# Six re-orderings in a five-stage transformer kernel: scores, biases, gates, Gelu buffers, query eviction, C products

**Profiler page.** One profiled execution on the slowest core, in us unless ns is written; L12 is line 12 of the kernel. 1 busy time (PEld: TensorE's weight loads), 2 busy tenths in 40 slices (PEclk: granted clock), 3 DMA queues, 4 the chain that ended last, 5 costly groups with the idle time before them and its releaser, 6 DMA issues.

```text
span 2737.3 us, 37853 instructions
## 1 busy us (share of the span) xinstructions
PE 2349.8 (86%) x14178; PEld 1309.6 (48%) x14226; DVE 1784.4 (65%) x2357; ACT 1731.4 (63%) x3437; POOL 1076.9 (39%) x833
## 2 busy tenths in 40 slices
PE   4887989889888798988988889898898878989889
PEld 2554545552455454554255445455425544545542
DVE  4577979663457696965345769796534577878643
ACT  2446959468355695946834569694574457777657
POOL 0001949433200293942410039394150005848515
PEclk9999999999899999999989989998999999989899
DMA  6000101004100010100400001010040000001013
GB/s 199 9 1 16 47 17 47 9 9 112 32 9 1 16 47 16 47 8 9 124 21 9 1 24 39 24 39 9 14 122 10 1 1 32 31 32 39 1 34 102
DMA packets 45856, 92.95 MB, mean 34 GB/s; under 512 B 9687, under 2 KB 27486, under 8 KB 45662
## 3 DMA queue, kind: packets, MB, share of 16 engines
q1 hardware_dynamic: 43486, 88.30, 10.4%
q10 hardware_dynamic: 2176, 2.10, 0.2%
HBM read 86.97 MB, written 3.41 MB: 33 GB/s over the span
## 4 chain that ended last, share of the span: by engine, by line
PE 53%; DVE 14%; issue 14%; ACT 11%; POOL 7%; DMA 1%; SPq 1%; DVEq 0%; POOLq 0%; ACTq 0%
PE ps L1520 16%; PE ps L1514 8%; POOL region L510 5%; ACT region L597 4%; PE ps L1333 4%; PE ps L1350 4%; PE ps L1246 4%; DVE region L896 3%; PE ps L1365 3%; PE ps L1274 2%; PE ps L1238 2%; DVE stats L844 1%; PE ps L1467 1%; PE ps L1233 1%; DVE region L905 1%
## 5 line engine op out<-in xcount | busy, mean ns | idle before, releaser
L455 POOL TENSOR_TENSOR rstd<-var_eps,minus_half 128x2 f32<-128x2 f32 x56 | 41.9, 748 | 873.9 <-DVE var_eps L855 759.3
L1514 PEld LDWEIGHTS ps<-ident,region 128*128 128x128 f32 x1920 | 247.5, 145 | 285.5 <-issue 216.7
L699 ACT ACTIVATE region<-region,small 128x510 f32<-128x510 f32 x512 | 368.3, 719 | 21.8 <-DVE xT L1122 9.2
L597 ACT ACTIVATE region<-ps,region 128x256 f32<-128x256 f32 (+1 forms) x512 | 221.7, 446 | 197.1 <-DVE region L896 197.1
L707 ACT ACTIVATE region<-region 128x512 f32<-128x512 f32 x480 | 338.1, 707 | 0.6 <-PE ps L1514 0.2
L495 POOL TENSOR_TENSOR region<-region 128x512 f32<-128x512 f32 x256 | 324.1, 1277 | 18.1 <-DVE region L1122 11.3
L1122 DVE TENSOR_TENSOR_SCAN region<-region,ps 128x512 f32<-128x512 f32 x256 | 312.4, 1220 | 21.2 <-ACT region L699 3.5
L1514 PE MATMUL ps<-ident,region 128*128 128x128 f32 x1920 | 296.7, 279 | 31.8 <-ACT region L707 31.8
L746 ACT ACTIVATE region<-ps,small 128x1024 f32<-128x1024 f32 x256 | 271.2, 1110 | 62.2 <-PE ps L1552 62.2
L1350 PE MATMUL ps<-ident,region 128*128 128x128 f32 x1408 | 212.3, 297 | 106.7 <-ACT region L597 60.4
L1520 PE MATMUL ps<-region,ident 128*128 128x512 f32 x512 | 270.3, 613 | 0.0
(11 more groups left out here) (217 smaller groups left out, 4259.8 us busy)
## 6 DMA issues: line engine op xcount, KB each, us to landing
region<-c_dram SPq DMA_DIRECT2D x64, 512.0 KB, 3.7
region<-gates_dram SPq DMA_DIRECT2D x256, 128.0 KB, 2.8
ctx_in<-in_ctx SPq DMA_DIRECT2D x8, 256.0 KB, 3.4
x_in<-in_x SPq DMA_DIRECT2D x8, 256.0 KB, 3.0
w_in<-in_inT SPq DMA_DIRECT2D x2, 1024.0 KB, 8.3
mask_in<-in_mask SPq DMA_DIRECT2D x8, 256.0 KB, 3.0
side<-in_side SPq DMA_DIRECT2D x8, 256.0 KB, 2.9
out<-x ACTq DMA_DIRECT2D x8, 256.0 KB, 2.3
```

Source lines behind the costliest of these rows:

```text
L597: ins = actv.activation(probs[g % 2][:, i, 0:w], src, ACT.Exp, bias=neg_max[:, tt, h:h + 1], accum_out=row_sum[:, tt, h:h + 1])
L699: actv.activation(dA[:, p % 2, :].rearrange("p (g t) -> p g t", g=PAIR)[:, :, 1:], delta[:, m, :].rearrange("p (g t) -> p g t", g=PAIR)[:, ...
L1514: ins = pe.transpose(ps[:, BU_BANK + q % 4, of(0, tt)], buT[n % 2][:, tt, m * P:(m + 1) * P], ident[:])
```

**Old kernel.**

| what | value |
|---|---|
| median of 3 runs | 2736.89 us (2731.68 to 2741.64) |
| profiled execution, its time | 2739.06 us |
| its span | 2737.3 us |
| granted TensorE clock, mean | 0.947 |
| busy PE, DVE, ACT, POOL | 86%, 65%, 63%, 39% |
| chain that ended last: PE, DVE, issue, ACT, POOL | 53%, 14%, 14%, 11%, 7% |

**Computes.**

```python
x = x + attention(layernorm(x))                      # n = 0: 16 heads of 16, causal
x = x + cross_attention(ctx, layernorm(x))           # n = 1: with bv, bo; window mask
x = x + conv_mlp(layernorm(x))
for i in range(2):                                   # Mamba layers
    h = h + mamba_block(rmsnorm(h, norm_w[i]), ...)
#   step: h = dA * h + (d_t * u_t) * B_t;  y = sum over n of h * C_t   (16 states n, 512 channels)
x = x + cross_attention(layernorm(x), ctx, script_mask, mask)   # n = 2: scores * script_mask, then mask
# mixture of 16 experts, 8 heads of 32 features per token, the two best experts kept
hmid = gelu(einsum('td,edi->tei', t, W1) + b1)
eo = einsum('tei,eio->teo', hmid, W2) + b2
out = (eo of the two best experts * their softmax weights).sum() ; x = x + out @ Wo + bo
```

**Patch.**

1. Attentions 0 and 1: scores are issued two groups ahead, and VectorE copies transposes out two groups behind its maxima (one and one before).
2. Biases: in the setup each bias is split into three bf16 parts, laid on three partitions by a mask, and enters PSUM as a three-row bf16 matmul.
3. Mixture: gates are turned after the sixth up pair, down matmuls begin at the eighth pair and go two per pair until they are two behind (five before), and eight Gelu buffers take the place of six. The turn's end is signalled ahead of TensorE's last filler matmuls.
4. Attention 2: the second query tile is evicted ahead of the first exponentials.
5. Mamba: GpSimd multiplies two pieces by C in one instruction; the sum runs six pieces behind.

```diff
-LAG = 5
+LAG = 6
-DOWN_LAG = 5
+DOWN_LAG, GATES_AT = 7, 5
 HMIDS = DOWN_LAG + 1
...
-                    for p in range(PIECES):
-                        n, m = p // DT, p % DT
+                    for pair in range(PIECES // 2):
+                        n, m = 2 * pair // DT, 2 * pair % DT
...
-                        pool.wait_ge(sem["h_ready"], l * PIECES + p + 1)
-                        pool.tensor_tensor(h_of[p % HB], h_of[p % HB], c_bc[n // NC % 2][:, n % NC, :], ALU.mult)\
-                            .then_inc(sem["hc_ready"], 1)
+                        pool.wait_ge(sem["h_ready"], l * PIECES + 2 * pair + 2)
+                        both = h_pairs[pair % (HB // 2)]
+                        c_n = c_bc[n // NC % 2][:, n % NC:n % NC + 1, :].to_broadcast([P, 2, TOK])
+                        pool.tensor_tensor(both, both, c_n, ALU.mult).then_inc(sem["hc_ready"], 2)
...
+                        if g == 0 and n == 2:
+                            query(n, 1)
                         actv.wait_ge(sem["max_ready"], GROUPS * n + g + 1)
...
-                        if g == 0:
+                        if g == 0 and n < 2:
                             query(n, 1)
...
-                            if g >= 1:
-                                evacuate(g - 1)
+                            if g >= 2:
+                                evacuate(g - 2)
...
-                    pe.matmul(bank.rearrange("p (t d) -> p t d", t=2), ones[b0:b0 + 1, :],
-                              bias_rows[b0:b0 + 1, i // 4:i // 4 + 1, :].to_broadcast([1, 2, D]), start=True, stop=False)
+                    pe.matmul(bank.rearrange("p (t d) -> p t d", t=2), ones_bf[b0:b0 + 3, :],
+                              bias_parts[b0:b0 + 3, i // 4:i // 4 + 1, :].to_broadcast([3, 2, D]), start=True, stop=False)
...
-                    ahead = 3 if n == 2 else 1
+                    ahead = 3 if n == 2 else 2
...
-                    for v in range(PAIRS_E + DOWN_LAG):
-                        if v < PAIRS_E:
-                            up_e(v)
-                        if v < DOWN_LAG:
+                    done = 0
+                    for v in range(PAIRS_E):
+                        up_e(v)
+                        if v < GATES_AT:
                             keep_busy(6, DOWN_BANK)
-                        if v == DOWN_LAG + 1:
+                        if v == GATES_AT:
                             pe.wait_ge(sem["gates_ready"], 1)
                             for tt in range(TT):
                                 ins = pe.transpose(ps[:, DOWN_BANK + 1, of(0, tt)], gates[:, tt, :], ident[:])
                             ins.then_inc(sem["gatesT_ps"], 1)
+                            keep_busy(8, DOWN_BANK)
+                        if v == DOWN_LAG:
+                            keep_busy(8, DOWN_BANK)
                             pe.wait_ge(sem["gatesT_sb"], 1)
-                            keep_busy(24, DOWN_BANK + 1)
-                        if v >= DOWN_LAG:
-                            down_e(v - DOWN_LAG)
+                        due = min(v - 1, 2 * (v - DOWN_LAG) + 2) if v >= DOWN_LAG else 0
+                        while done < due:
+                            down_e(done)
+                            done += 1
+                    while done < PAIRS_E:
+                        down_e(done)
+                        done += 1
...
+                pe.nop().then_inc(sem["turn_ended"], 1)
                 keep_busy(14, 5)
-                end_turn(pe, turn)
+                pe.wait_ge(sem["turn_opened"], turn + 1)
```

More of the change, by code:

```diff
@@ L61 @@
 LASTING = """
-    const_loaded ternary_loaded first_w_loaded expert_w_loaded attn_w_loaded rest_w_loaded   (weights and
+    const_loaded bias_loaded ternary_loaded first_w_loaded expert_w_loaded attn_w_loaded rest_w_loaded   (weights and
     constants are in SBUF)
@@ L122, in program @@
         minus_half = sb("minus_half", [P, TT])
-        bias_rows = sb("bias_rows", [P, 2, D])
+        bias_parts = sb("bias_parts", [P, 2, D], BF16)
+        ones_bf = sb("ones_bf", [P, P], BF16)
+        part_mask = sb("part_mask", [P, 3])
         b_kp = {n: sb(f"b_kp{n}", [P, 2, KD]) for n in (1, 2)}
@@ L241, in program @@
         window_f = part([S])
+        bias_rows = part([2, D])
+        bias_high = part([2, D], BF16)
         taken[0] = 0
@@ L251, in program @@
         bT = part([TT, 2 * NS])
-        h_of = [part([TOK]) for _ in range(4)]
+        h_pairs = [part([2, TOK]) for _ in range(2)]
+        h_of = [pair[:, i, :] for pair in h_pairs for i in range(2)]
         last_tap = h_of[:DT - 1]
@@ L259, in program @@
         h_of += [xT[:, 0, :], xT[:, 1, :], side_rows[:, 0, :], side_rows[:, 1, :]]
+        h_pairs += [xT[:], side_rows]
         HB = len(h_of)
@@ L277, in program @@
         gates_dram = nc.dram_tensor("gates_dram", (EXP * MHD, TOK), F32, kind="Internal").ap()
-        hmid = [part([4, TOK]) for _ in range(HMIDS)]
+        hmid = [(t[:, 0:2, :], t[:, 2:4, :]) for t in (part([4, TOK]) for _ in range(HMIDS - 2))]
+        hmid += [(xT[:], ctxT[:]), (h_res[:].rearrange("p (a b) d -> p a (b d)", b=2), side_rows)]
         gate_bc = [part([KD, TOK]) for _ in range(GATE_BUFS)]
@@ L360, in _ @@
                 load(w_e1[32 * j:32 * j + 32], a["W1"].rearrange("e d i -> d e i"), "expert_w_loaded")
+            for i in range(8):
+                r = 32 * (i % 4)
+                load(bias_rows[r:r + 32, i // 4, :], a[BIAS_ROWS[min(i, 6)]].partition_broadcast(32), "bias_loaded")
             load(w_up_f, cols("w1T"), "ternary_loaded")
@@ L369, in _ @@
                     load(w_attn[n, c][:], cols(f"x{n}_{c}T"), "attn_w_loaded")
-            for i, name in enumerate(BIAS_ROWS):
-                r = 32 * (i % 4)
-                load(bias_rows[r:r + 1, i // 4, :], a[name], "attn_w_loaded")
             for l in range(2):
@@ L438, in _ @@
             run_turn(TURNS - 1, False)
-        N_CONST, N_ATTN, N_REST = 4, 2 * 4 + len(BIAS_ROWS), 2 * 4 + 1 + 2 + 2
+        N_CONST, N_ATTN, N_REST = 4, 2 * 4, 2 * 4 + 1 + 2 + 2
         @block.gpsimd
@@ L745, in moe @@
                             actv.wait_ge(sem["down_e_done"], v - HMIDS + 1)
-                        actv.activation(hmid[v % HMIDS][:, 2 * (w % 2):2 * (w % 2) + 2, :],
+                        actv.activation(hmid[v % HMIDS][w % 2],
                                         ps[:, 2 * (w % UP_SETS):2 * (w % UP_SETS) + 2, :], ACT.Gelu,
@@ L788, in _ @@
                 dve.tensor_copy(exact[:], src)
+            dve.memset(ones_bf[:], 1.0)
+            in_setup_order(dve.tensor_reduce(part_mask[:], ident[:].rearrange("p (g j) -> p j g", j=32)[:, 0:3, :],
+                                             AX.X, ALU.add))
+            dve.wait_ge(sem["bias_loaded"], 16 * 8)
+            flat_b, flat_p, flat_h = (t.rearrange("p a b -> p (a b)") for t in (bias_rows, bias_parts[:], bias_high))
+            in_setup_order(dve.tensor_copy(flat_h, flat_b))
+            in_setup_order(dve.tensor_tensor(flat_b, flat_b, flat_h, ALU.subtract))
+            in_setup_order(dve.tensor_scalar(flat_p, flat_h, part_mask[:, 0:1], None, ALU.mult))
+            in_setup_order(dve.tensor_copy(flat_h, flat_b))
+            in_setup_order(dve.tensor_tensor(flat_b, flat_b, flat_h, ALU.subtract))
+            in_setup_order(dve.scalar_tensor_tensor(out=flat_p, in0=flat_h, scalar=part_mask[:, 1:2], in1=flat_p,
+                                                    op0=ALU.mult, op1=ALU.add))
+            in_setup_order(dve.scalar_tensor_tensor(out=flat_p, in0=flat_b, scalar=part_mask[:, 2:3], in1=flat_p,
+                                                    op0=ALU.mult, op1=ALU.add))
             dve.wait_ge(sem["ternary_loaded"], 16 * 2)
@@ L941, in attention @@
                         late_values(1)
-                    for g in range(GROUPS + 1):
+                    for g in range(GROUPS + (1 if n == 2 else 2)):
                         if n == 2:
@@ L1562, in down_e @@
                             ins = pe.matmul(ps[32 * j:32 * j + 32, DOWN_BANK + v % 2, :], w_e2[:, v // KD, :],
-                                            hmid[v % HMIDS][:, j, :], start=True, stop=True)
+                                            hmid[v % HMIDS][j // 2][:, j % 2, :], start=True, stop=True)
                         ins.then_inc(sem["down_e_done"], 1)
-                    for v in range(PAIRS_E + DOWN_LAG):
-                        if v < PAIRS_E:
-                            up_e(v)
-                        if v < DOWN_LAG:
+                    done = 0
+                    for v in range(PAIRS_E):
+                        up_e(v)
+                        if v < GATES_AT:
                             keep_busy(6, DOWN_BANK)
-                        if v == DOWN_LAG + 1:
+                        if v == GATES_AT:
                             pe.wait_ge(sem["gates_ready"], 1)
```

**Effect.** Run time went down by 3.7%.

The changed kernel takes 2633.7 us (median of 4 runs, 2630.74 to 2639.5) against 2735.3 us for the kernel before in the same series: a ratio of 0.9628, 95% interval 0.9615 to 0.964, or 101.6 us less. The profiled execution has a span of 2633.4 us and a mean granted TensorE clock of 0.951.

The account below looks back on a forecast made before the run. No single engine was taken to bound the kernel; each stage has its own loop. Terms of 24 us per turn, 96 over four turns, give 2641 us; allowing for new waits, 2648 us was predicted, range 2615 to 2692.

Parts of the forecast that it names:

- Attention 1: 59 to about 52 us, as TensorE becomes the limit: Attention 1: transposes and values leave the loop of exponentials, so TensorE, busy 48.33 of 59 us, limits; about 52 us.
- the 4.4 us that leaving transposes and values out would give: Attention 1: the 6.46 us loop without transposes and values leaves about 4.4 us per two groups.
- Attention 0: some 4 us per turn: Attention 0: some 4 us less; with attention 1, 11 us per turn.
- Attention 2: 4 us of a wait of 5.32 us: Attention 2: TensorE stands 5.32 us for a query tile evicted behind the first exponentials; 4 us taken as won.
- Bias: 1.91 to about 0.5 us, 4 us per turn on the path: Ahead of attention 1, behind both Mamba layers, partly behind two attentions: two bias matmuls, 1.91 to about 0.5 us; 4 per turn.
- Mixture: the middle cancels, the end gives 4 us per turn: Mixture: doubled down matmuls cost ScalarE about what earlier gates give; two pairs outstanding instead of five at the end, 4 us.
- The earlier turn signal: 1 us per turn: Turn's end: signalling the turn earlier gives 1 us per turn.
- The Mamba loop: nothing: Mamba loop: TensorE is busy all 78 us; pairing relieves only GpSimd, so nothing is counted.
- the feared slower case: Mamba loops: paired product takes 3.1 us, GpSimd limits all eight, about 140 us, ending near 2780 us; slower given 0.03.
- The setup's extra work hides behind the weights: Setup: its extra work hides behind the loading of weights.

**Why the prediction was right in its sum, and which of its steps were not.**

The kernel became 101.6 us faster (2735.3 to 2633.7 us), where 2648 us were forecast, with 2615 to 2692 as the range, and the terms added up to 2641. Its largest cause is the new order in attentions 0 and 1: with scores and copies of the transposes one group ahead and behind as before, and all else changed, the kernel took 2670.45 us, 36.8 us more. The rest is shared by the early query eviction of attention 2 (27.1 us more without it), the bf16 bias rows (23.9) and the mixture's order (21.7).

- *Attention 1: 59 to about 52 us, as TensorE becomes the limit.* The first half of the mechanism was right: the exponentials left the chain. The second half was right only in part, and the size too large: the stage went from 63.7 to 58.6 us in three of four turns (60.2 in the first), from the query on. TensorE alone holds the chain where the mask sets in and for two groups behind it, with scores, transposes, mask and values without a gap. In the other stretches the chain goes from scores through VectorE's maximum and copy back to transposes and values, a loop that the forecast did not count. Either way two groups take 5.69 us, or 6.21 us where both have a mask (0.54 us each), so the loop is shortened from 6.46 to 5.69 us and not to the 4.4 us that leaving transposes and values out would give. TensorE is busy for 87% of the stage.
- *Attention 0: some 4 us per turn.* Too small: 212.9 to 188.9 us over four turns, 6 us per turn. The loop of exponentials, scores and maximum that was to be left shows here, at 4.31 us for two groups (exponentials from 1363.04 to 1367.35 us), in turn with stretches through VectorE's maxima and copies. Another 8.2 us over four turns were gained ahead of it at the turn's start, where the matmuls spend less time at a granted clock of 0.50, which was not foreseen. The kernel before took 12.1 us there in its fourth turn, less than the changed kernel's 12.6 to 12.8, and no run put the turn's end back alone, so nothing shows that an edit made these 8.2 us; in the sum they are luck.
- *Not foreseen: it takes both engines.* With the scores two groups ahead on TensorE but VectorE's copies only one behind, the kernel took 2718.0 us, 84.3 us more than with both and 47.6 us more than with neither. VectorE then waits (7.2 us in a stretch of 37 us of attention 1) for transposes that TensorE has put behind the new scores, while the maximum of those scores stands ready behind the copy. The prediction treated the change as one of TensorE's order. (VectorE's half without TensorE's was not run.)
- *Attention 2: 4 us of a wait of 5.32 us.* The wait and its cause were right: with the eviction put back alone the 5.32 us return and the kernel takes 27.1 us more. The size agrees as measured (294.1 to 278.3 us over four turns, 4.0 per turn), but partly by luck: the changed kernel's own turns take 67.8 to 73.2 us there, at mean granted clocks of 0.87 to 0.77, and with the eviction put back each turn takes 74.7 us at 0.82.
- *Bias: 1.91 to about 0.5 us, 4 us per turn on the path.* Two bias matmuls now take 0.53 us. Float32 rows alone put back cost 23.9 us, 6 per turn: 5.8 us over four turns ahead of attention 1, 11.1 in the Mamba layers, 2.6 in attention 1 and 3.0 in the mixture, for which the prediction counted nothing, although a bias of 1.91 us stood on the chain at the mixture's end. So the term of 4 us per turn was too small by 2. The Trainium skill's page "FP8 and Floating Point Precision", section "TensorE Precision Notes", says that a true float32 matmul makes four passes through the array; the ratio 1.91 / 0.53 = 3.6 here is near that.
- *Mixture: the middle cancels, the end gives 4 us per turn.* Right: 99.5 to 94.9 us. The thirteenth Gelu pair starts 45.95 us after the stage's first projection (46.63 before), from it to the last pair's Gelu it is 44.5 us in both kernels, and from there to the last projection 8.4 us before and 4.4 after. The faster bias is a part of this: with the mixture's order put back alone the stage took 4.4 us more per turn, with float32 bias rows put back alone 0.7 us more.
- *The earlier turn signal: 1 us per turn.* Wrong: from the last projection to the next turn's first query it takes 15.5 to 16.2 us before and 15.8 to 15.9 after. TensorE's filler matmuls were not what the turn's end waited for; some 3.3 us pass at the turn's end without a visible releaser, in both kernels.
- *The Mamba loop: nothing.* Right: with single products the two Mamba stages took 487.4 and 484.8 us, as with pairs. A pair takes 2.37 us on GpSimd, not the 3.1 us of the feared slower case. TensorE does four transposes in 0.44 us and a sum in 0.86 us per piece, back to back.
- *The setup's extra work hides behind the weights.* Wrong by 1.4 us: the first query starts at 39.98 us and not 38.63. Loads are issued one after another at 0.42 us and a gap each, and eight bias loads now stand ahead of the weights that the setup waits for.

So attentions 0 and 1 were mis-sized in opposite directions, the bias rows were under-counted by 2 us per turn, and the turn's signal brought none of the 1 us that it was given. That the terms, 96 us in all, came within 6 us of the measured 101.6 is partly luck, as these errors cancel and 8.2 us came from the turn's start.

**What to carry to other kernels.**

When a loop crosses several engines, re-order it on all of them: work issued early on one engine can cost time (here 47.6 us) if its consumer still stands behind the old work in another engine's list. Read from the chain which engines' lists hold the loop together, and before pricing the gain count every instruction of the new limit, masks too, and every loop that stays beside it. Where a stage's start has an unexplained difference, look at the granted clock before crediting the edit, and compare turns and runs of the same code.

**What the runs showed of the hardware.**

The granted clock moved whole stages that no edit touched. Windows of 10 us at the start of the first Mamba stage in the third turn, first the run with the mixture's order put back, then the changed kernel (stretch; its length, busy PE, PEld, DVE, ACT, POOL, with instructions; granted clock; DMA share; GB/s):

```profile
1534.45:1544.45 10.00, 10.00 (x20) 4.33 (x21) 4.92 (x10) 6.00 (x9) 1.79 (x2) 0.83 0.01 2
```

```profile
1528.45:1538.45 10.00, 10.00 (x24) 4.50 (x25) 6.50 (x12) 7.66 (x12) 2.90 (x2) 1.00 0.01 2
```

Their Mamba code is the same, but the first projections take 5.41 us in one and 3.71 us in the other, and the two layers 987.4 against 972.2 us over four turns, at mean clocks of 0.93 and 0.94 to 0.96. The changed kernel has the slow start too, in the first layers of its second and fourth turns (5.41 us again, at 0.83). Why the clock falls at one start and not at another was not isolated.

Of the 15.4 us that the Mamba layers gained with the whole change, 11.1 are the bias rows'. The other 4.3 us go with the clock: two of the kernel before's eight layers take 125.0 us each, at 0.93, and the other six 122.3 to 123.4 us at 0.94, where with the float32 bias rows put back alone all eight take 122.8 to 123.0 us at 0.94. So neither the paired products nor the sum one piece later shows a gain.

Put back one at a time, the five parts add up to 36.8 + 27.1 + 23.9 + 21.7 + 2.8 = 112.3 us by the medians, against 101.6 for the whole change. In the profiled executions alone the spans add up to 36.0 + 22.8 + 22.5 + 20.2 + 1.1 = 102.6 us, against 103.9. So no saving or cost that arises only from these five together is shown; executions of one kernel differ by more than the 2.8 us of the smallest part (2630.74 to 2639.5 for the changed kernel).

The turn's start shows the same (windows of the changed kernel, then of the kernel before):

```profile
1342.00:1346.00 4.00, 3.22 (x9) 1.89 (x8) 0.87 (x2) 0.60 (x1) 0.00 (x0) 0.50 0.46 131
...
1350.00:1354.00 4.00, 2.55 (x22) 1.79 (x23) 2.50 (x4) 0.75 (x5) 0.00 (x0) 1.00 0.00 0
```

```profile
1388.00:1392.00 4.00, 3.21 (x7) 1.75 (x8) 0.95 (x2) 0.60 (x1) 0.00 (x0) 0.50 0.39 129
...
1396.00:1400.00 4.00, 2.40 (x20) 1.48 (x18) 2.10 (x3) 0.06 (x1) 0.00 (x0) 0.91 0.00 0
1400.00:1404.00 4.00, 4.00 (x10) 1.92 (x9) 0.69 (x1) 1.91 (x9) 0.00 (x0) 0.66 0.00 0
```

Both kernels come to it from a wait on TensorE, of 3.44 us in the changed kernel and 3.38 us in the kernel before, and both are at 0.50 behind it, 1.2 of the full 2.4 GHz; the changed kernel is at 1.00 in the window from 1350 us, the kernel before falls again at 1400 us (0.66), and the stage is 12.7 against 15.3 us long. The other values are means of windows with both levels. The Trainium skill's page "TensorE: Matmul & The Clock Gate", section "Part 1: The HAM clock gate", says that the clock has these two levels and that recent activity of the engine decides between them; the rows agree on the levels.
